# Decay factors in PSUM, an accumulating DMA in the recurrence, and ScalarE in the routing stage of a Mamba-like layer with a mixture of experts

### What does this kernel compute?

```python
# x: (8, 1024, 256), N = 8 states, E = 15 experts, top 3, F = 256, shared expert FS = 512
def step(h, inp):                      # over t, on layernorm(x)
    dA = exp(soft_clamp(dt_t[:, :, None] * A[None], -8, 8, 0.5))
    h = h * dA + (dt_t * x_t)[:, :, None] * B_t[:, None, :]
    h = where(t % 10 == 0, h * min(20 / (norm(h) + 1e-8), 1), h)
    y = einsum('bdn,bn->bd', h, C_t) + D_param * x_t
x = x + ys
xt = layernorm(x)
scores = softmax(xt @ gate_w.T); comb = normalised top 3 of scores
y  = sum over experts of comb * (gelu(g) * xh * mult) @ fc2_w.T + bias   # (xh, g) = xt @ fc1_w.T + b
ys = (gelu(gs) * xs * s_mult) @ s_fc2_w.T + s_fc2_b                       # shared expert
out = x + y + ys
```

### Which lines change?

In the recurrence the decay factors lie in four PSUM banks, two for each half, with a single SBUF buffer for the Tanh; before, both steps used two SBUF buffers. The blocks that ScalarE scaled are added to the output in SBUF by one accumulating DMA a unit, issued by GpSimd, in place of two matmuls with the identity and an addition by VectorE. Gate and value of the shared expert share one bank, and turned rows, logits and norms another. The normalisation moves from ScalarE to GpSimd. In the routing stage ScalarE makes the one-hot matrices of the slots (Abs, then Relu) and copies the residual rows into PSUM, onto which fc2 adds; GpSimd's products and its addition of the bias go, its half of the gating products goes to VectorE, and the first loads are put in another order.

```diff
...
-            z = [in_arena(arena_x, free_x, KD * T).rearrange("p (k t) -> p k t", k=KD) for _ in range(2)]
+            tanh_z = in_arena(arena_x, free_x, KD * T).rearrange("p (k t) -> p k t", k=KD)
...
-            TURN, SUM, SUM_SQ, GATE, XS, XN_TURN = 0, 2, 3, 4, 5, 6
+            def decay(k):
+                return bank[:, 2 * k:2 * k + 2, :].rearrange("p b t -> p (b t)")
+
+            TURN, FC, SHARED = 4, 6, 7
             STEPS = ((0, 1), (2, 3), (4, 5), (6,), (7,))
             ON_DVE, ON_ACT = (0, 1, 4), (2, 3)
             BY_DVE, BY_ACT, BY_PE = len(ON_DVE), len(ON_ACT), len(STEPS)
 
-            norms_in_psum = bank[:, SUM_SQ, D:D + NORMS]
+            norms_in_psum = bank[:, SHARED, 64:64 + NORMS]
...
+                        wait(act, decay_made, 2 * j)
                         for k in range(KD):
-                            wait(act, scanned, 2 * (j - 2) + k + 1)
-                            act.activation(z[j % 2][:, k, :], dtT4[:, k, b % KEEP, :], ACT.Tanh,
-                                           scale=a_neg[:, k, n:n + 1]).then_inc(tanh_made, 1)
+                            last = act.activation(tanh_z[:, k, :], dtT4[:, k, b % KEEP, :], ACT.Tanh, scale=a_neg[:, k, n:n + 1])
+                        last.then_inc(tanh_made, 1)
 
                     def exps(j, k):
-                        act.wait_ge(tanh_made, 2 * j + k + 1)
-                        act.activation(z[j % 2][:, k, :], z[j % 2][:, k, :], ACT.Exp, scale=DA_HALF / SHARP)\
-                           .then_inc(decay_made, 1)
+                        act.wait_ge(tanh_made, j + 1)
+                        wait(act, scanned, 2 * (j - 1) + k + 1)
+                        act.activation(decay(k), tanh_z[:, k, :], ACT.Exp, scale=DA_HALF / SHARP).then_inc(decay_made, 1)
 
                     def scale_y(j, q):
                         b, n = j // N, j % N
-                        order = ON_ACT.index(q)
                         act.wait_ge(turned, BY_PE * j + q + 1)
-                        wait(act, y_summed, BY_ACT * (j - 2) + order + 1)
+                        wait(act, scaled_in, 16 * (j - 1))
...
-                        act.activation(hid[q % HIDS][:, 0, :], bank[:, GATE, :], ACT.Copy).then_inc(gate_kept, 1)
-
-                    def normalise(g):
-                        act.wait_ge(off_made, g + 1)
-                        wait(act, xn2_turned, g - 1)
-                        wait(act, xn2_stored[g % 2], 16 * (g // 2))
-                        for i in range(GT):
-                            last = act.activation(xn2[g % 2][:, i, :], y_acc[g // 2 % ACCS][:, g % 2 * GT + i, :], ACT.Identity,
-                                                  bias=off[g % 2][:, i:i + 1], scale=rstd[g % 2][:, i:i + 1])
-                        last.then_inc(xn2_made, 1)
-
-                    def copy_xnT(g):
-                        act.wait_ge(xn2_turned, g + 1)
-                        wait(act, x_done, KS * (g - 1))
-                        wait(act, logits_done, g - 1)
-                        act.activation(xnT[g % 2], bank[:, XN_TURN:XN_TURN + KD, :], ACT.Copy).then_inc(xnT_made, 1)
+                        act.activation(hid[q % HIDS][:, 0, :], bank[:, FC, :], ACT.Copy).then_inc(gate_kept, 1)
+
+                    def copy_xnT(g, k):
+                        act.wait_ge(xn2_turned, KD * g + k + 1)
+                        if k == 0:
+                            wait(act, x_done, KS * (g - 1))
+                            wait(act, logits_done, g - 1)
+                        act.activation(xnT[g % 2][:, k, :], bank[:, SHARED, :], ACT.Copy).then_inc(xnT_made, 1)
...
+                    def normalise(g):
+                        pool.wait_ge(off_made, g + 1)
+                        wait(pool, xn2_turned, KD * (g - 1))
+                        wait(pool, xn2_stored[g % 2], 16 * (g // 2))
+                        for i in range(GT):
+                            last = pool.tensor_scalar(xn2[g % 2][:, i, :], y_acc[g // 2 % ACCS][:, g % 2 * GT + i, :],
+                                                      rstd[g % 2][:, i:i + 1], off[g % 2][:, i:i + 1], ALU.mult, ALU.add)
+                        last.then_inc(xn2_made, 1)
+
+                    def add_scaled(j):
+                        b, n = j // N, j % N
+                        if n == 0:
+                            pool.wait_ge(acc_loaded[b % ACCS], 16 * (b // ACCS + 1))
+                        pool.wait_ge(y_scaled, BY_ACT * (j + 1))
+                        wait(pool, scaled_in, 16 * j)
+                        pool.dma_start(y_acc[b % ACCS][:, 4:7, :], scaled[j % 2][:].rearrange("p (t d) -> p t d", t=3),
+                                       accum_op=ALU.add).then_inc(scaled_in, 16)
...
+                        if j > 2:
+                            add_scaled(j - 3)
                         for g in group_at(j, ROOTED):
                             rstds(g)
-                    add_square(UNITS - 2)
-                    add_square(UNITS - 1)
+                            normalise(g)
...
-                    def sum_y(j):
-                        b, n = j // N, j % N
-                        if n == 0:
-                            wait(pe, sum_taken, BY_ACT * b)
-                        pe.wait_ge(y_scaled, BY_ACT * j + 1)
-                        pe.matmul(bank[:, SUM, :], ident[:], scaled[j % 2][:, 0:2 * D], start=(n == 0), stop=(n == N - 1))\
-                          .then_inc(y_summed, 1)
-                        pe.wait_ge(y_scaled, BY_ACT * j + 2)
-                        if n == 0:
-                            wait(pe, norms_checked, b)
-                        pe.matmul(bank[:, SUM_SQ, 0:D], ident[:], scaled[j % 2][:, 2 * D:3 * D], start=(n == 0),
-                                  stop=(n == N - 1)).then_inc(y_summed, 1)
-
                     def add_squares(b):
                         pe.wait_ge(sq_made, (N - 1) * (b + 1))
+                        wait(pe, norms_checked, b)
+                        wait(pe, xnT_made, KD * min(EARLY, 2 * b))
+                        wait(pe, logits_kept, min(EARLY, 2 * b - 1))
                         for k in range(KD):
                             last = pe.matmul(norms_in_psum, ones[:], sq[b % 2][:, k, :], start=(k == 0), stop=(k == KD - 1))
                         last.then_inc(sq_summed, 1)
 
-                    def fc1(q, h, done, kept):
+                    def fc1(q, h):
                         g, i = q // KS, q % KS
-                        pe.wait_ge(xnT_made, g + 1)
-                        wait(pe, kept, q)
+                        if h == 0:
+                            pe.wait_ge(xnT_made, KD * (g + 1))
+                            wait(pe, x_kept, q)
+                        else:
+                            pe.wait_ge(gate_kept, q + 1)
                         for k in range(KD):
-                            last = pe.matmul(bank[:, (GATE, XS)[h], :], sw1[:, k, (FS, 0)[h] + i * P:(FS, 0)[h] + (i + 1) * P],
+                            last = pe.matmul(bank[:, FC, :], sw1[:, k, (FS, 0)[h] + i * P:(FS, 0)[h] + (i + 1) * P],
                                              xnT[g % 2][:, k, :], start=(k == 0), stop=(k == KD - 1))
-                        last.then_inc(done, 1)
-
-                    def logits(g, first):
-                        for i in (first, first + 1):
+                        last.then_inc((gate_done, x_done)[h], 1)
...
-                        dve.tensor_tensor_scan(h, z[j % 2][:, k, :], h, 0.0, ALU.mult, ALU.add).then_inc(scanned, 1)
+                        dve.tensor_tensor_scan(h, decay(k), h, 0.0, ALU.mult, ALU.add).then_inc(scanned, 1)
...
-                    def take_sum(b):
-                        dve.wait_ge(y_summed, BY_ACT * N * (b + 1))
-                        flat = y_acc[b % ACCS][:].rearrange("p t d -> p (t d)")
-                        for at, n, which in ((4 * D, 2 * D, SUM), (6 * D, D, SUM_SQ)):
-                            dve.tensor_tensor(flat[:, at:at + n], flat[:, at:at + n], bank[:, which, 0:n], ALU.add)\
-                               .then_inc(sum_taken, 1)
-
                     def measure(g):
                         b = g // 2
                         dve.wait_ge(y_added, BY_DVE * N * (b + 1))
-                        dve.wait_ge(sum_taken, BY_ACT * (b + 1))
+                        dve.wait_ge(scaled_in, 16 * N * (b + 1))
...
-                    def add_bias(j):
-                        pool.wait_ge(xm_loaded[j % 2], 16 * (j // 2 + 1))
-                        pool.tensor_tensor(xm[j % 2][:], xm[j % 2][:], sb2[:].unsqueeze(1).to_broadcast([P, GT, D]), ALU.add)\
-                            .then_inc(bias_in, 1)
-
-                    def glu(q):
-                        j, i = q // KS, q % KS
-                        pool.wait_ge(gelu_made, q + 1)
-                        wait(pool, o_done, 2 * (j - 1))
-                        pool.tensor_tensor(sglu[j % 2][:, i, :], hid[q % HIDS][:, 0, :], hid[q % HIDS][:, 1, :], ALU.mult)\
```

(146 more changed lines are left out.)

56 lines of the change are left out of this document (24 added, 32 removed).

### What did one profiled run look like?

The page is one execution under the profiler, slowest core; times in us unless marked ns, Lnnn a source line. Parts: engine busy times, 40 slices in busy tenths (PEclk is TensorE's granted clock), DMA queues, the critical chain, the costliest instruction groups (busy, mean ns, idle before and its releaser), DMA issues. The chain is left out here.

```text
span 1821.8 us, 25551 instructions
## 1 busy us (share of the span) xinstructions
PE 1501.2 (82%) x6120; PEld 962.4 (53%) x6120; DVE 1277.6 (70%) x2347; ACT 889.4 (49%) x1543; POOL 1303.2 (72%) x889
## 2 busy tenths in 40 slices
PE   6882657888797878782788878699999999999995
PEld 2431434545454545452566657466666666666663
DVE  5665788798797979783878787444566666666665
ACT  6886757668686858652222221133333333333332
POOL 6887999898989989863454664266666666666663
PEclk9995768899998989895899888799999999999998
DMA  3744132636364453426877665223444454545454
GB/s 139 271 162 164 47 127 70 219 105 215 105 226 131 133 174 104 150 90 223 301 283 247 244 210 185 93 88 135 132 159 165 154 171 148 173 145 175 148 173 143
DMA packets 98875, 297.33 MB, mean 163 GB/s; under 512 B 18097, under 2 KB 19121, under 8 KB 98609
## 3 DMA queue, kind: packets, MB, share of 16 engines
q1 hardware_dynamic: 74512, 223.44, 35.8%
q0 software_dynamic: 19968, 54.55, 8.7%
q10 hardware_dynamic: 4256, 17.71, 2.9%
HBM read 183.98 MB, written 111.67 MB: 162 GB/s over the span
## 5 line engine op out<-in xcount | busy, mean ns | idle before, releaser
L713 POOL TENSOR_TENSOR state<-arena_x,b_all 128x1024 f32<-128x1024 f32 x128 | 411.6, 3233 | 31.2 <-issue 25.9
L831 DVE TENSOR_TENSOR_SCAN state<-arena_x,state 128x1024 f32<-128x1024 f32 x128 | 372.6, 2912 | 39.7 <-POOL state L713 39.7
L2183 PE MATMUL bank<-arena_dt,xgT 128*128 x832 | 393.8, 596 | 0.1
L739 PE MATMUL bank<-ident,state 128*128 128x128 f32 x1024 | 196.3, 324 | 164.7 <-DVE y_acc L841 58.9
L2148 POOL DMA_INDIRECT choice_out<-ye,ids x208 | 205.7, 989 | 163.6 <-DVE ye L2283 160.2
L739 PEld LDWEIGHTS bank<-ident,state 128*128 128x128 f32 x1024 | 159.1, 212 | 257.1 <-DVE state L831 133.1
L2269 DVE TENSOR_TENSOR hid<-bank,arena_x 128x512 f32<-128x512 f32 x208 | 143.8, 691 | 184.2 <-PE bank L2183 184.2
L2139 POOL DMA_INDIRECT xg<-x_norm,tokens x208 | 202.3, 973 | 70.7 <-issue 60.9
L2249 ACT ACTIVATE gluT<-bank 128x256 f32<-128x256 f32 x208 | 79.7, 383 | 321.7 <-PE bank L2192 317.1
L2200 PE MATMUL bank<-arena_x,gluT 128*128 x832 | 213.9, 380 | 0.0
L768 PE MATMUL bank<-arena_x,arena_dt 128*128 128x512 f32 x416 | 201.8, 609 | 0.0
(11 more groups left out here) (221 smaller groups left out, 2564.3 us busy)
## 6 DMA issues: line engine op xcount, KB each, us to landing
b_all<-bc_rows SPq DMA_DIRECT2D x64, 512.0 KB, 4.4
hid_rows<-arena_dt SPq DMA_DIRECT2D x52, 512.0 KB, 5.5
hidr<-hid_rows SPq DMA_DIRECT2D x48, 512.0 KB, 5.4
y_in<-choice_out SPq DMA_DIRECT2D x32, 768.0 KB, 4.9
xin_in<-in_x SPq DMA_DIRECT2D x16, 512.0 KB, 3.5
x_skip<-xin_in SPq DMA_DIRECT2D x16, 512.0 KB, 2.7
x_norm<-arena_x SPq DMA_DIRECT2D x16, 512.0 KB, 5.2
arena_x<-hid_rows SPq DMA_DIRECT2D x16, 512.0 KB, 5.5
```

The costliest lines, as they stand in the source:

```text
L713: pool.tensor_tensor(state[j % STATES][:, :, here], gT4[:, :, b % KEEP, here], b_all[j % BUFS][:, here].unsqueeze(1).to_broadcast([P, KD, ...
L739: last = pe.transpose(bank[:, TURN + (BY_PE * j + q) % 2, i * D + k * P:i * D + (k + 1) * P], state[j % STATES][:, k, t // GT * CH + t % G ...
L831: dve.tensor_tensor_scan(h, z[j % 2][:, k, :], h, 0.0, ALU.mult, ALU.add).then_inc(scanned, 1)
L2183: last = pe.matmul(bank[:, 2 + s, :], xgT[s][:, k, :], w1[:, k, ds(e_no * (2 * F), 2 * F)], start=(k == 0), stop=(k == KD - 1))
```

### How fast was the old version?

| What | us |
|---|---|
| median of 3 runs | 1816.93 (1816.24 to 1818.41) |
| the profiled execution's own time | 1823.57 |
| its span | 1821.8 |
| TensorE busy | 1501.2 |
| GpSimd (POOL) busy | 1303.2 |
| VectorE (DVE) busy | 1277.6 |
| ScalarE (ACT) busy | 889.4 |

### What was expected?

The prediction took GpSimd to pace the recurrence before and VectorE after, and VectorE to be busiest in the routing stage. It summed 1817 - 90 (recurrence) - 20 (routing) = 1707 us, but said 1712, range 1670 to 1775.

### Faster or slower?

Faster: a run takes 4.2% less time than it did.

| What | before | after |
|---|---|---|
| median, us | 1817.67 (4 runs) | 1742.30 (4 runs, 1737.64 to 1746.30) |
| ratio after to before | | 0.9582, 95% interval 0.9552 to 0.9611 |
| span of the profiled execution | 1821.8 | 1742.4 |
| last scan of the recurrence starts at | 805.1 | 726.2 |
| from there to the first gather of the experts | 359.1 | 359.3 |

The account below looks back on a forecast made before the run.

Parts of the forecast that it names:

- GpSimd sets the pace of the recurrence: Recurrence: GpSimd, busy 114.5 of 120 us, sets the pace; waits inside its instructions go, giving up over 2.5 us a unit.
- The forecast durations: Recurrence, decay in PSUM: product 2.35 us, addition of squares about 0.6 (estimate), scan 2.3, each near its shortest.
- The added work: Recurrence: GpSimd takes on perhaps 1 us a unit for issuing the accumulating DMA and 0.6 for normalising (estimates).
- VectorE then becomes the limit: Recurrence: VectorE limits at 7.9 us a unit, about 8.7 with waits, against 10.1; 64 x 1.4 = 90 us saved.
- TensorE loses two sums a unit and stays below: Recurrence: TensorE, busy 100.3 of 120 us, loses the two sums and so stays below VectorE's time a unit.
- 20 us from the routing stage: Routing stage: VectorE, busy 79.9 of 100 us, gives work up; 20 us saved for 16 groups, shorter start included.
- strongest way to the other side: Recurrence: accumulating DMA lands late, ScalarE waits, a unit lasts 10.6 us, kernel about 1829 us; chance of slower 0.06.

### Why the time fell by 75 us and not by 105

The main cause of the measured outcome is that the scan no longer reads two SBUF operands while GpSimd works. Put back into SBUF alone, in the changed kernel, the decay factors cost 159 us (1901.39 against 1742.30). Put into PSUM alone, in the kernel before (with the sums of the scaled blocks and of the squares left out), they save 102 us (1821.23 to 1718.93). From the kernel before to the changed one the scan's mean fell from 2.87 to 2.28 us, GpSimd's product from 3.09 to 2.48, its addition of squares from 1.47 to 0.68, each to near its shortest duration of before.

Point by point:

- *The forecast: GpSimd sets the pace of the recurrence, by waits inside its instructions, and these waits go.* Right: it was busy 604 of 642 us before, 463 of 564 after, though it had taken on the DMA issues and the normalising. The forecast durations, 2.35, 0.6 and 2.3 us, were measured as 2.48, 0.68 and 2.28. The added work was put at 1 and 0.6 us a unit; the DMA issue takes 0.90 and the normalising 0.56 (15.2 us in 27 units).
- *The forecast: VectorE then becomes the limit, busy 7.9 us a unit and 8.7 with its waits, so 90 us are saved.* Half right. A unit took 8.9 us (564.4 us over 63.5 units), and the recurrence from first to last scan gave 77.5 us. But VectorE's work fell further than forecast, to 7.3 us a unit (463.5 us in all), and its waits were 1.6 us a unit, not 0.8: the two errors nearly cancel, which is luck. The forecast did not price that gate and value of the shared expert share one PSUM bank. TensorE makes the value only after ScalarE has copied the gate, and VectorE waited 73.0 us in the recurrence for it. With two banks, and the value's matmuls in their old place, VectorE had the same work, the recurrence was 27.4 us shorter and the kernel took 1711.39 us, 31 less. So VectorE's work was not the limit. That run left half of each Exp out of PSUM to free the bank, and it doesn't tell the second bank from the earlier matmuls.
- *The forecast: TensorE loses two sums a unit and stays below.* Too simple. The sums had taken 116 us of the recurrence, but TensorE's busy time fell by only 58 (495.9 to 438.1). Its 512-column matmuls took 26.7 us more than before (196.2 to 222.9), at a granted clock of 0.84 in place of 0.88. And its place in the order, the value behind the gate's copy, held VectorE up though neither was full.
- *The forecast: 20 us from the routing stage, since VectorE is busy 80% of it and gives work up, a shorter start included.* Wrong; this is the step that failed. The stretch from the last scan to the first gather took 359.1 us before and 359.3 after (to the first fc2 matmul 50.6 and 48.7 us), although VectorE had 60 us less work in 279 and the 24 short activations fit beside ScalarE's rest (197 of 279 us). VectorE's busy share was not the limit. TensorE is busy 229 to 231 of 279 us, and in most slots it also waits for a serial chain on VectorE: from adding the last output, through the three best and the ranks, to the copy of the ranks. Those waits were 43.7 us before and 42.6 after. What was taken from VectorE lies behind that copy, and one gating product more (0.69 us) went onto the chain. With GpSimd's scalings (next point) spaced out, moving both gating products of the chain behind the ranks took 14.6 us off the kernel (1736.97 to 1722.42) and 17.8 off the stage. It took no work from VectorE (196.7 us in the stage, then 196.3). TensorE waited 11.4 us less for the ranks, and its matmuls took 6.5 us less. That shows the chain; but one of the two products had been on it before the change as well, so, by that count, only about half of the gain is what the change had put there (an estimate).
- *What else ate of those 20 us.* GpSimd, with no part in the slots left, ran four scalings of the expert weights without a gap, 13.6 us, and VectorE's 12-element instructions took 3 us each meanwhile; TensorE waited 15.4 us once. Spacing them out cut that wait to 6.7 us, but the stage by 2.4 us only; the kernel went from 1742.3 to 1737.0, within the scatter. So that is a small part.
- *The forecast's strongest way to the other side: the accumulating DMA lands so late that ScalarE waits for it and a unit lasts 10.6 us.* It did not come about: ScalarE waited 4.1 us once, and without the DMA the kernel took 1736.27 us, 6 less. In the kernel with two banks, whose units last 8.5 us, ScalarE already waits for it, 40.5 us in the recurrence.

In sum the two stages gave 77.5 us in place of 90, and 0 in place of 20; the forecast of 1712 us was 30 too low, and its range, 1670 to 1775, held the time. Whether the shared bank's 31 us and the chain's 15 add up in one kernel was not tried. The kernel with the factors back in SBUF is 82 us slower than the kernel before. Most of that stands in its scans, which took 443.9 us in sum against 370.4, some of them over 6 us where the longest had been 4.39. Why they grew is open; the single decay buffer and GpSimd's added work are candidates that no run separates.

On two engines meeting, the Trainium skill's page "SBUF — State Buffer", section "Who interferes with whom", says that a VectorE instruction with two SBUF inputs contends with a GpSimd instruction that reads SBUF, over a port pair that is an exclusive lock. The trace agrees: with two SBUF inputs the scan took 2.25 to 4.39 us, with one input in PSUM it takes 2.26 to 2.29 us in all 128 cases, beside a GpSimd busy 82% of the time.

### What carries over to other kernels?

Compare an instruction's mean with its shortest: if the form is the same and the mean is a third longer, look at what the neighbour engine does in that time, and move one operand out of SBUF before moving work between engines. A busy share near 80% says little when another engine waits in most rounds for one serial chain on it: here only work on that chain counted, so look at the order before the load. When PSUM is full, weigh what each bank decouples; here one bank for gate and value, with the order of matmuls that it forces, cost 31 us. And when work leaves an engine, look for what it now runs without a gap.

### What did the runs show of the hardware?

- VectorE can stay blocked for longer than one GpSimd instruction: with the factors back in SBUF a scan of 2.27 us took 11.10 us, over two products, the addition of squares, another product, a DMA issue and a last product; the longest took 11.89. The page "SBUF — State Buffer" of the Trainium skill, section "Summary: rules for kernel authors", has the second of the two blocked until the first finishes. Here the measurement is longer, and it decides.
- Small VectorE instructions suffer as much as large: a copy and two other steps on 12 elements took 3.0 to 3.5 us beside GpSimd products of 3.2 to 3.8 us, and 0.17 us otherwise. One check of 103 elements took 0.25 us in the changed kernel, with an input in PSUM. It took 2.19 us in the median where, in the kernel before, the factors alone were put into PSUM and this check was given two SBUF inputs.
- TensorE's granted clock in the recurrence was 0.88 of full speed before, 0.84 after and 0.76 with the factors in SBUF again, a mix of its two levels, 1.2 and 2.4 GHz. Its 512-column matmuls took 610, 668 and 767 ns in the mean. So its busy shares, 77%, 78% and 64% of the stage, hold slowed matmuls as well.
- An accumulating DMA of 384 KB costs GpSimd 0.82 to 1.57 us to issue. ScalarE writes the Exp of 1024 columns to PSUM in 1.03 us and to SBUF in 1.06.
